# CIN and top network on one core: 14 of 20 product pairs in fp32r parts, low parts shared by GpSimd and VectorE, accumulators in one PSUM bank a chunk

**Profiler page.** One profiled execution on the slowest core, in us unless ns is written; L12 is line 12 of the kernel. 1 busy time (PEld: TensorE's weight loads), 2 busy tenths in 40 slices (PEclk: granted clock), 3 DMA queues, 4 the chain that ended last, 5 costly groups with the idle time before them and its releaser, 6 DMA issues.

```text
span 1356.4 us, 13276 instructions
## 1 busy us (share of the span) xinstructions
PE 1263.3 (93%) x4028; PEld 717.9 (53%) x4028; DVE 1214.2 (90%) x1085; ACT 522.2 (38%) x685; POOL 444.7 (33%) x393
## 2 busy tenths in 40 slices
PE   0389999999999999999999999999999999999998
PEld 0245555555555555565555555555555555555555
DVE  2189999989998999989999999998999898998996
ACT  0133533444333443335344343443434353432443
POOL 6673034700545005530148103470054500100000
PEclk9999999999999999999999999999999999999999
DMA  6275666545566455556654546664556664554640
GB/s 163 56 242 175 217 222 223 158 170 178 173 217 225 166 176 196 170 185 221 216 181 156 184 155 222 223 200 136 185 172 200 225 210 162 183 188 141 221 156 0
DMA packets 116260, 245.90 MB, mean 181 GB/s; under 512 B 11314, under 2 KB 23587, under 8 KB 112260
## 3 DMA queue, kind: packets, MB, share of 16 engines
q1 hardware_dynamic: 99364, 238.40, 51.4%
q0 software_dynamic: 9984, 2.58, 2.1%
q10 hardware_dynamic: 6880, 4.53, 1.3%
HBM read 232.68 MB, written 12.78 MB: 181 GB/s over the span
## 4 chain that ended last, share of the span: by engine, by line
PE 49%; DMA 33%; issue 5%; DVE 4%; SPq 4%; POOL 3%; ACT 2%; DVEq 0%; ACTq 0%
DMA xb<-x_dram 23%; PE acc L722 20%; PE acc L705 14%; DMA x_dram<-xdup 8%; PE acc L715 5%; PE acc L718 4%; SPq L323 3%; DVE zlow L619 3%; POOL emb L373 3%; ACT xdup L460 1%; PE dup L694 1%; DVE z L613 1%; PE top L744 1%; SPq L317 1%; PE acc L726 1%
## 5 line engine op out<-in xcount | busy, mean ns | idle before, releaser
L722 PE MATMUL acc<-z,w_sb 128*128 128x512 f32 x1408 | 662.6, 596 | 5.0 <-DVE z L613 5.0
L466 ACT ACTIVATE zhigh<-zfull 128x1024 fp32r<-128x1024 f32 x256 | 270.6, 1057 | 530.4 <-DVE zfull L613 524.5
L613 DVE TENSOR_TENSOR z<-xb,h 128x1024 f32<-128x1024 f32 x384 | 459.9, 1211 | 13.6 <-ACT h L480 12.6
L722 PEld LDWEIGHTS acc<-z,w_sb 128*128 128x128 f32 x1408 | 267.0, 190 | 228.6 <-issue 202.3
L373 POOL DMA_INDIRECT emb<-in_tbl,idx x312 | 352.5, 1130 | 107.3 <-issue 100.0
L613 DVE TENSOR_TENSOR zfull<-xb,h 128x1024 f32<-128x1024 f32 x256 | 310.0, 1211 | 56.0 <-DMA xb<-x_dram 56.0
L619 DVE TENSOR_TENSOR zlow<-zfull,zhigh 128x1024 fp32r<-128x1024 f32 x256 | 322.4, 1259 | 6.6 <-ACT zhigh L466 6.5
L715 PE MATMUL acc<-zhigh,whigh 128*128 128x512 f32 x512 | 290.5, 567 | 0.0
L715 PE MATMUL acc<-zhigh,wlow 128*128 128x512 f32 x512 | 201.2, 393 | 0.0
L705 PE MATMUL acc<-z,w_sb 117*128 117x512 f32 (+1 forms) x448 | 197.9, 593 | 1.2 <-DVE z L602 1.2
L718 PE MATMUL acc<-zlow,whigh 128*128 128x512 f32 x512 | 166.7, 407 | 27.6 <-DVE zlow L619 27.3
(11 more groups left out here) (67 smaller groups left out, 392.3 us busy)
## 6 DMA issues: line engine op xcount, KB each, us to landing
xb<-x_dram SPq DMA_DIRECT2D x128, 1024.0 KB, 5.4
z<-x_dram SPq DMA_DIRECT2D x31, 1792.0 KB
xb<-x_dram SPq DMA_DIRECT2D x32, 768.0 KB, 9.9
x_dram<-xdup SPq DMA_DIRECT2D x32, 390.0 KB
xb<-x_dram SPq DMA_DIRECT2D x64, 128.0 KB, 10.5
emb<-in_tbl,idx POOLq DMA_INDIRECT x312, 3.4
w_sb<-in_w ACTq DMA_DIRECT2D x10, 128.0 KB, 5.0
xb<-in_w ACTq DMA_DIRECT2D x8, 128.0 KB, 5.1
```

The lines of the kernel that those rows point to most:

```text
L466: act.activation(zhigh[:, grp.slot, :, :], zfull[:, grp.wait_slot, :, :], ACT.Copy).then_inc(high_ready, 1)
L613: dve.tensor_tensor(dst, xb[:, 2 * g:2 * g + 2, :], h[:, :].unsqueeze(1).broadcast_to([128, 2, N]), ALU.mult).then_inc(ready, 1)
L722: ins = pe.matmul(acc, w12_sb[:, WHOLE.index((layer, g)), i, :], z[:, grp.slot, i, :], start=(g == 0 and i == 0), stop=False)
```

**Timings so far.**

| what | value |
| --- | --- |
| time, median of 3 | 1355.47 us |
| the profiled execution's own time | 1358.29 us |
| its span | 1356.4 us |
| TensorE (PE) busy | 1263.3 us (93%) |
| VectorE (DVE) busy | 1214.2 us (90%) |
| ScalarE (ACT) busy | 522.2 us (38%) |
| GpSimd (POOL) busy | 444.7 us (33%) |
| granted TensorE clock, share of full | 0.996 |
| chain that ended last | PE 49%, DMA 33%, issue 5%, DVE 4%, SPq 4%, POOL 3%, ACT 2% |

**Computes.**

```python
B, F, D = (1024, 39, 16); HIDDEN = [128, 128, 128]
e = jnp.stack([tbl_i[ids[:, i]] for i in range(39)], axis=1)      # (B, F, D)
h = x
for i, (W, b) in enumerate(zip(Ws, bs)):
    Wr = W.reshape(F0, Fk, L)
    z = jnp.einsum('bfd,bgd->bfgd', x, h)
    cur = jax.nn.relu(jnp.einsum('bfgd,fgl->bld', z, Wr) + b[None, :, None])
    if i != n - 1:
        h, direct = cur[:, :L // 2], cur[:, L // 2:]
    else:
        direct = cur
    outs.append(direct)
z = jnp.concatenate(outs, axis=1).sum(-1)
h = jnp.concatenate([z, dense_ctx], axis=1)
h = relu(h @ W_top1 + b_top1); h = relu(h @ W_top2 + b_top2); y = h @ W_top3
```

**Patch.** The pairs of a layer are taken in the order 9, 8, 0, ..., 7, so that the odd tile comes first, and each has a kind. T is the odd tile: one fp32 tile and a half tile, whose fp32r passes come after the third pair. W is contracted whole, in fp32 (2 a layer). P and V are split (4 and 3 a layer, 14 of 20 in all). A P product goes to SBUF and its low part is made by GpSimd. A V product goes to PSUM (`zp`, one buffer), and VectorE makes its low part with one input in PSUM and one in SBUF. TensorE makes the four passes on the high part at once, and the two on the low part three pairs later. The three accumulators become one bank for all three layers of a chunk, two banks in turn. The gathers are cut into seven parts, one behind each layer's low parts on GpSimd. The load of the shifted tiles of layer 0 is issued behind all five loads of `xb`, not ahead of the last one. The last diff lines show TensorE's new functions; their old forms are in the code above.

```diff
-SPLIT_GROUPS = ((2, 4, 6, 8), (2, 4, 6, 8))
-WHOLE_RING = 4
+ORDER = (9, 8, 0, 1, 2, 3, 4, 5, 6, 7)
+KINDS = ("TPVPPVPWVW", "TPVPPVPWVW")
+QUAD_ORDER = (4, 0, 1, 2, 3)
+WHOLE_RING = 2
+POOL_RING = 4
...
+SPLIT = places("PV")
+WHOLE = places("W")
...
-GATHER = ((0, F // 3), (F // 3, 2 * F // 3), (2 * F // 3, F))
+GATHER = (0, 5, 11, 16, 22, 27, 34, F)
+GATHERED_AHEAD = 3
 EARLY = 30
-LOW_LAG = 2
-EVACUATE0_AT = 5
-EVACUATE2_AT = 3
+VECTOR_LAG = 2
+LOW_LAG = 3
+HALF_AT = 2
+EVACUATE0_AT = 6
+EVACUATE2_AT = 4
...
         z = sb("z", [128, WHOLE_RING, 2, N])
-        zfull = sb("zfull", [128, WAITING, 2, N])
+        ztile = sb("ztile", [128, N])
+        zfull = sb("zfull", [128, POOL_RING, 2, N])
         zhigh = sb("zhigh", [128, SPLIT_RING, 2, N], FP32R)
         zlow = sb("zlow", [128, SPLIT_RING, 2, N], FP32R)
...
-        acc0 = psum("acc0", [128, N])
-        acc1 = psum("acc1", [128, N])
-        acc2 = psum("acc2", [128, N])
+        acc = psum("acc", [128, 2, N])
+        zp = psum("zp", [128, 2, N])
...
+                if not last:
+                    for i, k in enumerate(QUAD_ORDER):
+                        if i == STORE_AT and two_more(bt, q):
+                            store_x(s + 2, q)
+                        spread_x(s + 1, q + 1, k, used=Group(s, q, 1, 2 * i + 1))
+                    if two_more(bt, q):
+                        shift_x(s + 2, q, used=mains(s, "L0", G0 - 1))
                 if q == 1 and tile_after_next(bt):
                     prefetch(bt + 2)
-                if not last:
-                    for k in range(QUADS):
-                        if k == STORE_AT and two_more(bt, q):
-                            store_x(s + 2, q)
-                        if k == SHIFT_AT and two_more(bt, q):
...
+            def low_part(grp):
+                pool.wait_ge(high_ready, grp.split)
+                wait_past(pool, low_done, grp.low_free)
+                pool.tensor_tensor(zlow[:, grp.slot, :, :], zfull[:, grp.pool_slot, :, :],
+                                   zhigh[:, grp.slot, :, :].bitcast(FP32), ALU.subtract).then_inc(pool_low, 1)
...
+            def gather_part(bt, q, layer):
+                part = (2 * (q - 2) + layer - 1) if q >= 2 else GATHERED_AHEAD + 2 * q + layer
+                if part >= 0:
+                    tile = bt + 2 if q >= 2 else bt + 1
+                    if tile_after_next(bt) if q >= 2 else more(bt):
+                        gather(tile, GATHER[part], GATHER[part + 1])
+            def step(bt, q, last):
+                s = bt * CPB + q
+                for layer in range(2):
+                    done = 0
+                    for o in range(XPAIRS):
+                        if KINDS[layer][o] != "P":
+                            continue
+                        low_part(Group(s, q, layer, o, last))
+                        if layer == 0 and done == SUM2_AT and not (first_tile(bt) and q == 0):
+                            sum_second(bt if q else bt - 1, (q - 1) % CPB, s - 1)
+                        if layer == 1 and done == SUM01_AT:
+                            sum_first(bt, q, s)
+                        done += 1
+                    gather_part(bt, q, layer)
...
+                act.wait_ge(full_ready, grp.split)
+                wait_past(act, main_done, grp.high_free)
+                wait_past(act, pool_low, grp.pool_before)
+                wait_past(act, vector_low, grp.vector_before)
+                src = zfull[:, grp.pool_slot, :, :] if grp.kind == "P" else zp[:, :, :]
+                act.activation(zhigh[:, grp.slot, :, :], src, ACT.Copy).then_inc(high_ready, 1)
+            def high_half(s, layer):
+                act.wait_ge(half_ready, 2 * s + layer + 1)
+                wait_past(act, half_done, 2 * s + layer)
+                act.activation(zlast[:, :], zp[:, 0, :], ACT.Copy).then_inc(half_high, 1)
...
+                bank = acc[:, nxt[1] % 2, :]
+                act.wait_ge(main_done, G0 if first else mains(s, "L0", G0 - 1))
...
+            def product(h, s, grp):
+                g, wide = ORDER[grp.o], h[:, :].unsqueeze(1).broadcast_to([128, 2, N])
+                x = xb[:, 2 * g:2 * g + 2, :]
+                if grp.kind == "T":
+                    wait_past(dve, main_done, grp.tile_free)
+                    dve.tensor_tensor(ztile[:, :], xb[:, T1 - 2, :], h[:, :], ALU.mult).then_inc(tile_ready, 1)
+                    wait_past(dve, vector_low, len(places("V")) * s + sum(place[0] < grp.layer for place in places("V")))
+                    dve.tensor_tensor(zp[:, 0, :], xb[:, T1 - 1, :], h[:, :], ALU.mult).then_inc(half_ready, 1)
+                elif grp.kind == "P":
+                    wait_past(dve, pool_low, grp.pool_done - POOL_RING)
+                    dve.tensor_tensor(zfull[:, grp.pool_slot, :, :], x, wide, ALU.mult).then_inc(full_ready, 1)
+                elif grp.kind == "V":
+                    wait_past(dve, vector_low, grp.vector_done - 1)
+                    dve.wait_ge(half_low, 2 * s + grp.layer + 1)
+                    dve.tensor_tensor(zp[:, :, :], x, wide, ALU.mult).then_inc(full_ready, 1)
                 else:
-                    wait_past(dve, multiplied, grp.free)
-                    dst, ready = z[:, grp.slot, :, :], z_ready
-                dve.tensor_tensor(dst, xb[:, 2 * g:2 * g + 2, :], h[:, :].unsqueeze(1).broadcast_to([128, 2, N]),
-                                  ALU.mult).then_inc(ready, 1)
+                    wait_past(dve, main_done, grp.slot_free)
+                    dve.tensor_tensor(z[:, grp.slot, :, :], x, wide, ALU.mult).then_inc(whole_ready, 1)
             def low_part(grp):
-                dve.wait_ge(high_ready, grp.kind_count)
-                wait_past(dve, multiplied, grp.free)
-                dve.tensor_tensor(zlow[:, grp.slot, :, :], zfull[:, grp.wait_slot, :, :],
-                                  zhigh[:, grp.slot, :, :].bitcast(FP32), ALU.subtract).then_inc(low_ready, 1)
...
+            def products(h, s, q, layer, last):
+                waiting = None
+                for o in range(XPAIRS):
+                    if layer == 0 and o % 2 == 0:
+                        k = QUAD_ORDER[o // 2]
+                        dve.wait_ge(xb_in[k], 16 * (3 if k == QUADS - 1 else 1) * (s + 1))
+                    grp = Group(s, q, layer, o, last)
+                    if waiting and grp.kind == "V":
+                        low_part(waiting)
+                        waiting = None
+                    product(h, s, grp)
+                    if o == 1:
+                        low_half(s, layer)
+                    if waiting and o >= waiting.o + VECTOR_LAG:
+                        low_part(waiting)
+                        waiting = None
+                    if grp.kind == "V":
+                        waiting = grp
+                if waiting:
+                    low_part(waiting)
...
+            def main_part(bank, s, grp):
+                if grp.kind == "T":
+                    pe.wait_ge(tile_ready, 2 * s + grp.layer + 1)
+                    ins = pe.matmul(bank, wtile_sb[:, grp.layer, :], ztile[:, :], start=True, stop=False)
+                elif grp.kind == "W":
+                    k = WHOLE.index((grp.layer, grp.o))
+                    pe.wait_ge(whole_ready, grp.whole)
+                    for i in range(2):
+                        ins = pe.matmul(bank, w12_sb[:, k, i, :], z[:, grp.slot, i, :], start=False, stop=False)
+                else:
+                    k = SPLIT.index((grp.layer, grp.o))
+                    pe.wait_ge(high_ready, grp.split)
                     for i in range(2):
                         for part in (whigh, wlow):
+                            ins = pe.matmul(bank, part[:, k, i, :], zhigh[:, grp.slot, i, :], start=False, stop=False)
+                ins.then_inc(main_done, 1)
+            def low_pass(bank, grp):
+                k = SPLIT.index((grp.layer, grp.o))
+                if grp.kind == "P":
+                    pe.wait_ge(pool_low, grp.pool_done)
                 else:
+                    pe.wait_ge(vector_low, grp.vector_done)
+                for i in range(2):
+                    ins = pe.matmul(bank, whigh[:, k, i, :], zlow[:, grp.slot, i, :], start=False,
+                                    stop=(grp.o == LAST_SPLIT[grp.layer] and i == 1))
+                ins.then_inc(low_done, 1)
+            def half_pass(bank, s, layer):
+                pe.wait_ge(half_low, 2 * s + layer + 1)
+                pe.matmul(bank, wlast_low[:, layer, :], zlast[:, :], start=False, stop=False)
+                pe.matmul(bank, wlast_high[:, layer, :], zlast[:, :], start=False, stop=False).then_inc(half_done, 1)
+            def layer12(bt, s, q, layer, last, between):
+                bank = acc[:, q % 2, :]
+                for o in range(XPAIRS):
+                    main_part(bank, s, Group(s, q, layer, o, last))
+                    if o == HALF_AT:
+                        half_pass(bank, s, layer)
```

(156 more changed lines are left out.)

142 lines of the change are left out of this document (47 added, 95 removed).

**Predicted.** The prediction took TensorE to bound each chunk, with VectorE just under and GpSimd a close rival. From 1355 us it took 90 us of savings and gave back 18 us (16 + 2), making 1283 us, range 1258 to 1325.

**After the run.** Change in run time: +0.7%.

The changed kernel takes 1363.5 us (median of 4 runs, 1362.5 to 1366.7), the one before 1354.7 us beside it: ratio 1.007 (95% interval 1.0049 to 1.009). It is slower by 0.7%, where 1283 us were forecast.

A forecast was written before the change was run, and what follows sets the result against it.

The forecast's parts named there:

- the allowance: Whole kernel: 0.5 us a chunk (16 us) given back for close engines, zp's one buffer and ScalarE's in-order queue.
- TensorE's saving: TensorE, each chunk: 2.0 us from six more split pairs plus 0.8 us of low-part waits go, 40.0 to 37.2 us.
- just under TensorE: VectorE, each chunk: 2.3 us less of about 38 us of work and shorter xb waits keep it below TensorE.
- The starting value: Kernel before: a chunk takes 40.0 us, from 50 half-tile rows, two a chunk, in 1000 us, bounded by TensorE.
- a mere help to VectorE: VectorE's waits for xb, 1.9 us a chunk, should shrink as the last xb transfer no longer follows the 1.8 MB load.
- GpSimd (34 us a chunk): GpSimd, each chunk: 8 low parts 19 us, gathers 12, sums 2.5, together 34 us, below TensorE's 37.
- The slowdowns with VectorE: VectorE's low part took 2.00 us when meeting a GpSimd operation; no such collisions were expected after the change.
- The strongest rival named: GpSimd's queue runs late: 34 + 7.5 = 41.5 us a chunk, about 1400 us; any slower outcome had chance 0.07.

**Why the prediction was wrong.**

**The main cause of the outcome** is a wait that the change made in ScalarE's queue. The change puts the gathers behind the low parts on GpSimd, the last of them at the end of the chunk ahead of the one in which ScalarE copies the gathered rows. That gather is issued at 312.3 us and has landed at 318.9; ScalarE waits 5.0 us of these for it, once a tile (four chunks), with the rounding that TensorE needs next queued behind the copy. TensorE idles 5.1 us, and works behind that at a granted clock of 0.50 for about 5.5 us, in which its passes follow each other at 0.43 us in place of 0.23. The third chunk takes 44.6 us, where a tile's first takes 37.7. With the copies moved five, four and three pairs later in the layer and nothing else changed, the third chunk took 38.3 us, the clock came back to 0.993, and the kernel took 1311.8 us, ratio 0.9658 to the kernel before. The wait and what hangs on it cost 4.1% of the time before, and the changed kernel ended 0.7% above it.

That it was the wait, and not the copies' own 4 us of work, was shown from the other side: with the copies left where they were and the last gather half a chunk sooner, the third chunk fell to 38.7 us and the time to 1336.0 us. That it was not GpSimd's load is shown by the late copies: GpSimd had the same work in both kernels.

Of the clock, the Trainium skill ("TensorE: Matmul & The Clock Gate", section "HAM oscillation — how this bites in real kernels") says that a gap in which TensorE waits for data lets its clock drop, and that the work behind the gap pays for it. The trace agrees: idle from 316.1 to 321.2 us, then 0.50 granted.

**The step that failed** is the allowance. The prediction wrote that "ScalarE serves everything in order" and gave 0.5 us a chunk for that, for close engines and for the single buffer of zp together. It named the right engine, but gave ScalarE's queue no wait for the last gather. That wait and the slow clock cost 6.3 us in the third chunk of a tile and 1.0 in the fourth, which starts late: 7.3 us a tile, 1.8 a chunk. The second and third chunks are longer than the first even with the copies late, by 1.6 and 0.6 us, 0.6 a chunk; in the second, VectorE waits 1.65 us for a slot that TensorE frees late, in a stretch with the top layers' matmuls. So a chunk took 40.1 us where 37.2 + 0.5 = 37.7 were forecast; over 32 chunks that is 77 of the 80 us between 1283 and the measured 1363.5.

**TensorE's saving (2.0 us of passes and 0.8 us of waits a chunk, so 37.2 us a chunk).** The waits for low parts went (20.9 to 5.0 us in 25 chunks). In an undisturbed chunk (no copies, no matmuls of the top layers) TensorE was busy 36.3 us after against 38.1 before. But VectorE did not stay "just under TensorE". Its work was well sized: 38 - 2.3 = 35.7 us forecast, 35.9 busy. What was left out is its waits: 0.85 us for h, which comes from TensorE by way of ScalarE, 0.5 for rounded parts, and about 0.5 of short gaps, together 37.7. Leaving out 2.8 us a chunk of TensorE's passes, with the copies late, shortened such chunks by 0.7 us only; one more VectorE operation of 1.2 us lengthened them by 1.0. So VectorE with its waits bounds them, TensorE close behind. That they took just the 37.7 us forecast is luck: the forecast had them bound by TensorE, with other terms.

**The starting value, 40.0 us a chunk put down to TensorE,** was an average over chunks with different limits. Two chunks of each tile stood at about 38.7 us; in these TensorE and VectorE were each busy for 38.1 us. The two others took 41.8 and 41.0, with waits of VectorE for xb of 3.2 to 3.9 and 2.8 to 3.4 us. These waits were counted as a mere help to VectorE. Putting the load of layer 0's shifted tiles behind the loads of xb, the index load behind both and the store one place later took the kernel before to 1323.9 us, ratio 0.9747, with no other part of the change. What the 14 split pairs, GpSimd's low parts and the new PSUM layout add to that, with the wait mended, is 156.0 to 153.0 us a tile. That is 21 us in 7 tiles, of which 12 are left in all: the changed kernel loses 6.6 us in the first turn of its loop and 2 us at the two ends.

**GpSimd (34 us a chunk)** was well sized: a low part took 2.40 us against the 2.4 estimated from narrower operations, and in a tile's first chunk GpSimd was busy 31.7 us and had gaps of 0.3 us between gathers besides. The slowdowns with VectorE were gone, as forecast; VectorE's low parts took 1.22 us on average, against the 2.00 of the one that met GpSimd before. The Trainium skill says so too ("SBUF — State Buffer", section "Who interferes with whom"): a VectorE instruction with at most one SBUF input, outside its two-port modes, does not contend with GpSimd. But the question put to GpSimd's row was only how much work it has. The one that decided was when its last gather lands, and who stands in order behind it. The strongest rival named, GpSimd's work and 7.5 us of waits bounding every chunk at 41.5 us, was not what happened; no row was given for the 7.5.

What stays open: the split of the 7.3 us between the idle time (5.1 us in TensorE's row) and the low clock was read from one trace and not tried by itself. The first turn of the loop has two longer chunks (44.7 and 46.6 us, one with a GpSimd issue gap of 7.7 us). They are there with late copies too (44.2 and 40.1 us, 6.6 more than the same chunks later); the cause was not looked into.

**What to carry to other kernels.**

When work moves to an engine that also issues transfers, ask of each transfer when its last part now lands, and what stands in order behind the instruction or queue entry that waits for it: one 5 us wait once in 160 us, with the slow clock behind it, cost 4.1% and took back the whole gain. Place waits on such transfers in a queue as late as their users allow. Before pricing a change by an average period, lay the periods side by side: those that differ have another limit, and here the cheapest part of the change, the order of the loads, was worth 2.5% alone. Count an engine's waits with its work before calling it the lesser bound.

**What the runs showed of the hardware.**

A GpSimd subtraction of 128x1024 fp32 took 2.40 us beside a VectorE that was busy almost throughout with operations that read at most one operand from SBUF, and neither slowed the other: VectorE's took 1.21 to 1.23 us, and the subtraction took 2.38 us where VectorE stood idle, at 321 us of the changed kernel. A VectorE product written to PSUM took 1.23 us against 1.21 to SBUF. In the changed kernel TensorE's clock fell behind each idle time of 5.0 to 5.4 us, once in each tile and once more in the loop's first turn (5.0 us), and not in the undisturbed chunks, where its waits were at most 0.7 us. Between 200 and 1200 us of the kernel before it fell twice, behind waits of 1.84 and 2.07 us.
